# Another order for the transfers that fill the stacked score operands of a decoder layer

**Profiler page.** One profiled execution on the slowest core, in us unless ns is written; L12 is line 12 of the kernel. 1 busy time (PEld: TensorE's weight loads), 2 busy tenths in 40 slices (PEclk: granted clock), 3 DMA queues, 4 the chain that ended last, 5 costly groups with the idle time before them and its releaser, 6 DMA issues.

```text
span 1561.8 us, 23196 instructions
## 1 busy us (share of the span) xinstructions
PE 1502.6 (96%) x7991; PEld 1101.5 (71%) x7991; DVE 659.2 (42%) x1281; ACT 626.8 (40%) x957; POOL 314.7 (20%) x266
## 2 busy tenths in 40 slices
PE   7989998998999999999999999999999999999998
PEld 5777777777777788888888886444458854444786
DVE  4566665665676646752124565322110032212012
ACT  4566565665667533323224432321123322111332
POOL 5343333333356233344300000000000000000000
PEclk8999999999999999999999999999999999999999
DMA  7545344435453622223233321222222214222122
GB/s 238 156 113 129 106 104 125 118 99 132 119 155 96 231 94 84 92 94 121 81 94 94 90 88 54 93 70 81 67 68 74 77 65 149 73 75 93 48 75 94
DMA packets 67056, 160.40 MB, mean 103 GB/s; under 512 B 9670, under 2 KB 10950, under 8 KB 66958
## 3 DMA queue, kind: packets, MB, share of 16 engines
q1 hardware_dynamic: 66412, 158.44, 34.3%
q10 hardware_dynamic: 576, 1.05, 0.2%
HBM read 124.44 MB, written 8.52 MB: 85 GB/s over the span
## 4 chain that ended last, share of the span: by engine, by line
PE 90%; issue 2%; SPq 1%; DMA 1%; DVE 0%; ACT 0%; POOL 0%; POOLq 0%; DVEq 0%; ACTq 0%
PE bank L1872 25%; PE bank L757 17%; PE bank L1283 14%; PE bank L1916 12%; PE bank L1583 11%; PE bank L805 3%; PE bank L768 2%; PE bank L779 2%; DMA stack<-bias_rows 1%; SPq L276 1%; PE bank L1928 1%; PE bank L1601 0%; PE bank L877 0%; PE bank L869 0%; PE bank L1305 0%
## 5 line engine op out<-in xcount | busy, mean ns | idle before, releaser
L1872 PE MATMUL bank<-x2t_hi,gu 128*128 128x512 f16 x896 | 339.6, 379 | 0.0
L1872 PE MATMUL bank<-x2t_lo,gu 128*128 128x512 f16 x896 | 339.6, 379 | 0.0
L618 DVE CUSTOM_DVE_ANT_0 biased_scores<-bank,diagonal 128x512 f32<-128x512 f32 (+3 forms) x256 | 120.3, 488 | 162.2 <-PE bank L768 148.9
L757 PE MATMUL bank<-t_hi,w_hi 128*128 128x512 f32 x408 | 175.7, 431 | 0.3 <-POOL t_lo L422 0.3
L757 PE MATMUL bank<-t_lo,w_hi 128*128 128x512 f32 x408 | 165.7, 406 | 0.0
L757 PE MATMUL bank<-t_hi,w_lo 128*128 128x512 f32 x408 | 164.3, 403 | 0.0
L1916 PE MATMUL bank<-wd,h_hi 128*128 128x512 f32 x416 | 162.2, 390 | 0.0
L1872 PEld LDWEIGHTS bank<-x2t_hi,gu 128*128 128x128 f16 x896 | 87.7, 98 | 105.5 <-issue 0.5
L1916 PE MATMUL bank<-wd,h_lo 128*128 128x512 f32 x416 | 161.9, 389 | 0.0
L1872 PEld LDWEIGHTS bank<-x2t_lo,gu 128*128 128x128 f16 x896 | 87.7, 98 | 105.0
L1782 DVE SCALAR_TENSOR_TENSOR gated<-bank,gated 128x512 f32<-128x512 f32 x56 | 38.7, 691 | 245.4 <-PE bank L1872 245.4
(11 more groups left out here) (176 smaller groups left out, 2497.3 us busy)
## 6 DMA issues: line engine op xcount, KB each, us to landing
gu<-in_gate_up SPq DMA_DIRECT2D x56, 512.0 KB, 3.5
stack<-qk SPq DMA_DIRECT2D x192, 128.0 KB, 2.4
w_raw<-in_wqkv SPq DMA_DIRECT2D x46, 512.0 KB, 3.7
dw_raw<-in_dense SPq DMA_DIRECT2D x42, 512.0 KB, 3.5
ctx_raw<-in_ctx SPq DMA_DIRECT2D x64, 256.0 KB, 2.7
wd_raw<-in_down SPq DMA_DIRECT2D x56, 256.0 KB, 2.7
att_t_scratch<-att_t SPq DMA_DIRECT2D x16, 256.0 KB, 4.2
resid<-in_x SPq DMA_DIRECT2D x2, 2048.0 KB, 10.4
```

The costliest lines, as they stand in the source:

```text
L618: last = nc.vector.tensor_tensor_reduce(out=biased_scores[:, lo:lo + width], in0=score[k][:, lo:lo + width], in1=diagonal[:, T - width:T], ...
L757: last = nc.tensor.matmul(proj[(par + kind) % 2][:, :], w_half[a][:, kind, c, :], x_half[b][:, batch, c, :], start=(n % (3 * C) == 0), sto ...
L1872: last = nc.tensor.matmul(bank[:, :], gu[:, p, g, c, :], x2t_half[half][:, b, c, :], start=(c == 0 and half == HI), stop=(c == C - 1 and h ...
```

**Old kernel.**

| | before |
|---|---|
| median of 3 runs | 1569.76 us |
| profiled execution, its own time | 1563.48 us |
| its span | 1561.8 us |
| mean granted TensorE clock | 0.984 |
| PE busy | 1502.6 us (96%) |
| DVE busy | 659.2 us (42%) |
| ACT busy | 626.8 us (40%) |
| POOL busy | 314.7 us (20%) |
| DMA | 160.40 MB, mean 103 GB/s |

**Computes.**

```python
def attn(x, w_qkv, b_qkv, w_out, b_out):          # 32 heads of 32
    qkv = jnp.einsum('bsd,od->bso', x, w_qkv) + b_qkv
    ...
    scores = jnp.einsum('bqhd,bkhd->bhqk', q, k) * scale
    scores = scores + alibi[None, :, None, :]      # slopes[h] * (key - (S - 1))
    scores = jnp.where(causal[None, None, :, :], scores, jnp.float32(-1000000000.0))
    attn = jax.nn.softmax(scores, axis=-1)
    out = jnp.einsum('bhqk,bkhd->bqhd', attn, v).reshape(B, S, D)
    return jnp.einsum('bsd,od->bso', out, w_out) + b_out

x = _layernorm(x + attn(x, ...))
x = _layernorm(x + xattn(x, ctx, ...))             # softmax(Q K^T * scale) @ ctx
x = _layernorm(x + (silu(x @ Wg.T) * (x @ Wu.T)) @ Wd.T)
```

**Modification.** Four edits. In each unit after the first the bias rows' transfer moves ahead of the wait for the queries and keys and of the heads' transfers. In the opening only the far rows of the first buffer are sent ahead; the stores of the bias rows to DRAM and the far rows of the second buffer go behind the first unit's heads, and the wait for the far rows ahead of the bias rows is dropped. The waits for the far rows follow: TensorE now waits for each buffer's, and ScalarE waits for the second buffer's before it writes over their source. The high maxima are sent when ScalarE has made them, the low ones when VectorE has.

```diff
--- before.py
+++ after.py
@@ -262,8 +262,8 @@
 
         def place_m(u, unit_par, pair):
 
-            wait(sp, m_done, u * 2 + pair + 1)
-            for half in (HI, LO):
+            for half, made in ((HI, m_hi_done), (LO, m_done)):
+                wait(sp, made, u * 2 + pair + 1)
                 row = TOP_ROW + half
                 target = stack[row:row + 1, unit_par, 0, 2 * pair:2 * pair + 2, :]
                 sp.dma_start(target.bitcast(fp32), m_half[half][:, pair, :].bitcast(fp32)).then_inc(m_placed[pair], 16)
@@ -275,6 +275,12 @@
                 rows, to = slice(HD * j, HD * j + HD), slice(HD * r, HD * r + HD)
                 sp.dma_start(stack[to, unit_par, :, j, :].bitcast(fp32),
                              qk[rows, a:b + 1:b - a, :].bitcast(fp32)).then_inc(stacked[j], 16)
+
+        def place_far(unit_par):
+
+            for n, row in enumerate((BIAS_ROW, TOP_ROW)):
+                far_rows = prob_t[row:P, 0, T * n:T * n + T].unsqueeze(1).broadcast_to([P - row, HG, T])
+                sp.dma_start(stack[row:P, unit_par, n, :, :].bitcast(fp32), far_rows).then_inc(stack_ready, 16)
 
 
         for k, (first, end) in enumerate(FIRST_CHUNKS):
@@ -293,19 +299,12 @@
         load_x(C + 2)
         load_x(C + 3)
         sp.wait_ge(rows_done, 7)
-        for unit_par in range(2):
-            for n in range(2):
-
-                far_rows = prob_t[ROWS:P, 0, T * n:T * n + T].unsqueeze(1).broadcast_to([P - ROWS, HG, T])
-                sp.dma_start(stack[ROWS:P, unit_par, n, :, :].bitcast(fp32), far_rows).then_inc(stack_ready, 16)
+        place_far(0)
         sp.wait_ge(bias_rows_done, 2)
-        sp.wait_ge(stack_ready, 64)
         for half in (HI, LO):
 
             row = BIAS_ROW + half
             sp.dma_start(stack[row:row + 1, 0, 1, :, :].bitcast(fp32), bias_rows[half][0:HG]).then_inc(bias_in, 16)
-        for half in (HI, LO):
-            sp.dma_start(dram["bias_rows"][:, half, :, :], bias_rows[half]).then_inc(bias_rows_stored, 16)
 
         def step(s, par, batch):
             if has(s, -2):
@@ -316,6 +315,7 @@
                 for n in range(C + XR, B * C):
                     load_x(n)
                 sp.wait_ge(bias_rows_stored, 32)
+                sp.wait_ge(bias_in, 32)
             if isinstance(s, int) and s in (UNITS - 2, UNITS - 1):
 
                 if s == UNITS - 2:
@@ -330,14 +330,20 @@
             if has(s, -1):
                 place_m(s - 1, 1 - par, 0)
             if has(s, 0):
-                wait(sp, qk_done, s * 2 + 2)
-                for j in range(HG if isinstance(s, int) and s == 0 else HG - 1):
-                    stack_head(s, par, j)
                 if not (isinstance(s, int) and s == 0):
                     wait(sp, t_scored, (s - 1) * HG * 3)
                     sp.dma_start(stack[BIAS_ROW:BIAS_ROW + 2, par, 1, :, :].bitcast(fp32),
                                  dram["bias_rows"][bass.ds(s % NG, 1), :, :, :].rearrange("a n j t -> (a n) j t")
                                  ).then_inc(bias_in, 16)
+                wait(sp, qk_done, s * 2 + 2)
+                for j in range(HG if isinstance(s, int) and s == 0 else HG - 1):
+                    stack_head(s, par, j)
+                if isinstance(s, int) and s == 0:
+
+                    for half in (HI, LO):
+                        sp.dma_start(dram["bias_rows"][:, half, :, :], bias_rows[half]).then_inc(bias_rows_stored, 16)
+                    sp.wait_ge(stack_ready, 32)
+                    place_far(1)
             if works(s, 2):
                 load_w(s + 2, Q)
             if isinstance(s, int) and s == UNITS + 2:
@@ -463,6 +469,7 @@
                 if isinstance(s, int) and s == 1 and j == 2:
                     act.wait_ge(bias_rows_stored, 32)
                     act.wait_ge(bias_in, 32)
+                    act.wait_ge(stack_ready, 64)
                 if isinstance(s, int) and s == UNITS + 2 and j == 0:
 
                     nc.scalar.activation(zero[:, :], zero[:, :], ACT.Sqrt, bias=0.0, scale=0.0)
@@ -835,8 +842,9 @@
                     pe.wait_ge(stacked[j], s * 48)
                     if j == 0:
                         pe.wait_ge(bias_in, 16 * (s + 1))
-                    if opening and j == 0:
-                        pe.wait_ge(stack_ready, 64)
+                    if j == 0 and isinstance(s, int) and s <= 2:
+
+                        pe.wait_ge(stack_ready, 32 * s)
                     score_piece(h, j, 1 - par, 0)
                     score_piece(h, j, 1 - par, 1)
                 if has(s, -2 if j else -3):
```

**Predicted.** TensorE was taken as nearly always busy in attention, its only regular wait at each unit's first head. Sum: 39 + 24 + 8 - 8 = 63 us; 1569.8 - 63 = 1507 us, between 1498 and 1526 us.

**Effect.** Faster: a run takes 4.0% less time than it did.

The kernel after takes 1504.82 us (median of 4 runs, 1502.74 to 1506.72), the kernel before 1568.28 us (median of 4, 1565.93 to 1570.28): ratio 0.9596, 95% interval 0.9575 to 0.9617. That is 63.5 us less.

A forecast was written before the change was run, and what follows sets the result against it.

The forecast's parts named there:

- The waits at the first heads go whole: Attention, first head of each unit after the first: with bias rows sent first, nearly all 39.1 us of TensorE's 15 waits return.
- The strongest way to the other side: First head's transfers, behind the bias rows, land as late; waits and low clock stay, 1573 us; chance of slower 0.02.
- The clock behind the waits comes back: After each first-head wait, 4.2 us at granted clock 0.59 costs 1.7 us; about 14 of them give another 24 us.
- The opening is shorter: First unit's heads start near 23.5 us: 7 us less, plus 1 to 2 of clock; ScalarE's far-row wait may cost 2 to 3.
- The low maxima cost 5 us in the units: With no idle time, TensorE meets VectorE's low maxima at the first head, 0.3 us once now; all units some 5 us.
- The early high maxima lie off the path: Sending the high maxima early gains only some 0.3 us of queue time, off the path.

**Why the prediction was right, and which of its terms were off.**

The main cause of the measured outcome is the place of one small transfer in SyncE's queue. Before, the bias rows of each unit were sent behind nine transfers of queries and keys that take 5.97 us to issue, though they could have gone first: moved ahead, they leave 1.5 us before the first of the nine; TensorE waited for them at 15 first heads, 39.1 us in all, and often ran on at a lower clock for some 4 us. With this one transfer moved ahead and everything else as before the kernel took 1510.2 us against 1567.53; with it moved back in the changed kernel, 1556.8 us. The whole change took it from 1568.3 to 1504.8 us.

**The waits at the first heads go whole (forecast 39 us): right.** The trace after has none of them. The strongest way to the other side, that the first head's own transfers would land as late as the bias rows did, didn't come about: these start at 176.75 us after, the head's scores at 182.46 us, with no idle time before them.

**The clock behind the waits comes back (forecast 24 us): right in kind, too large.** Two things had to be true. That the low clock follows from standing still was shown with 10 useless matmuls in each gap: the transfers stayed late, the clock behind the gap rose from 0.59 to 1.00, and the kernel got 18.7 us faster. The Trainium skill, page "TensorE: Matmul & The Clock Gate", section "What's actually happening", says that the default state is throttled and that activity releases the throttle, between the two levels 1.2 and 2.4 GHz; the trace agrees, with equal matmuls starting every 0.43 us behind an empty gap and every 0.23 us otherwise. The size failed at the count. I took one stretch, 4.2 us at 0.59, as what follows the wait in 14 of the 15 units after the first. TensorE in the 4.2 us behind other waits of the kernel before (stretch, us, busy, granted clock):

```profile
118.00:122.20 4.20, 4.07 (x37) 1.00 0.46 149
147.00:151.20 4.20, 4.20 (x31) 0.59 0.47 161
...
299.10:303.30 4.20, 4.05 (x31) 0.69 0.52 177
329.30:333.50 4.20, 4.04 (x37) 1.00 0.55 184
```

Three of the 14 show no drop at all, after waits of 2.17, 2.50 and 2.04 us; four have 0.59, the other seven 0.62 to 0.70. Summed over the 14, (1 - clock) x 4.2 us is 16.9 us in this execution, not 24.

**The opening is shorter (forecast 8 us, with 2 to 3 given back because ScalarE waits for the second buffer's far rows): right in the gain; the bill is larger and has another cause.** In the profiled execution the wait for the first head fell from 9.0 to 1.7 us, and the low clock behind it, 4.8 us at 0.50, that is 2.4 us, is gone: 9.7 us saved. Given back are 4.3 us of waiting for the first low maxima and (1 - 0.59) x 4.2 = 1.7 us of low clock behind that: 6.0 us. ScalarE did stand still until the second buffer's far rows had landed, for 3.73 us, but 2.85 of them it stood still before as well. It made the high maxima 1.27 us after TensorE had turned them, instead of 0.39 us in the changed kernel with the bias rows moved back; and that held up nothing, for the high and the low half were ready at 39.25 and 39.69 us, while SyncE, busy with what it had to issue before, came to them at 40.01 and 40.74 us:

```profile
33.85 1.59 SPq L283 DMA_DIRECT2D stack<-prob_t  x2
35.48 0.56 SPq L261 DMA_DIRECT2D w_raw<-in_wqkv  x1
36.09 2.84 SPq L252 DMA_DIRECT2D x_raw<-in_x_t  x4
39.06 0.90 SPq L261 DMA_DIRECT2D w_raw<-in_wqkv  x2
40.01 0.69 SPq L269 DMA_DIRECT2D stack<-m_hi  x1
40.74 0.65 SPq L269 DMA_DIRECT2D stack<-m_lo  x1
```

Three weights of 512 KB and four inputs of 256 KB, 2.5 MB, went onto the same queue just before the two small transfers, and TensorE had the low maxima only at 48.44 us, 7.0 us after their issue ended. Over the whole kernel a transfer of 128 KB from `qk` lands in a median of 2.4 us. Before, the same loads were issued by 42.3 us and the maxima only from 48.52 us on. The Trainium skill, page "DMA: Bandwidth & Descriptors", section "Queues, rings and completion order", says that each DMA engine consumes descriptors in ring order and that the semaphore's increment lands only after every earlier write of that engine; by that rule the small transfer waits for the loads ahead of it, and the trace agrees, with a DMA share of 1.04 and 1.06 in the stretches from 40.0 to 48.4 us.

The changed kernel with the bias rows moved back, and the one with the maxima sent together, have the same opening. There TensorE waited only 2.4 and 2.3 us for the low maxima, and had them 6.2 and 5.3 us after their issue ended, but in all three kernels 7.9 to 8.5 us after the last load's issue ended, wherever the maxima themselves had been issued. In those two the clock over 4.2 us behind the first head's wait was 0.67 and 0.72, not 1.00, and TensorE came to the maxima 1.1 to 1.4 us later; so the 4.3 us, and the split of gain and bill, are those of one execution. That the loads make the wait is argued from these traces; no run took the loads away.

**The low maxima cost 5 us in the units (forecast): wrong.** I took the 0.3 us wait of the first unit for that of every unit. It stayed a single wait of 0.3 us. In full units the value matmuls stand between the scores and the flip of the maxima: VectorE's low maxima start at 184.65 us and take 0.27 us, and TensorE comes to the turned scores at 185.22 us. The first unit has no values, and there alone TensorE comes too early. (The flip is the small matmul by which TensorE turns the maxima of a pair of heads into rows, twice a unit.)

**The early high maxima lie off the path: right within 2 us.** With them sent together again the changed kernel took 1506.7 us.

**Not foreseen:** TensorE now waits 3.4 us near the end of attention (0.3 before) for GpSimd's low half of an input chunk. GpSimd has there two splits of 3.65 and 3.61 us on top of its masks, and the units come faster; the kernel in which only the bias rows moved has the same wait of 3.4 us. Behind it the clock is 0.62 over 4.2 us, 1.6 us more.

The sum in the traces: to the second flip, 60.19 us before and 54.09 us after, 6.1 us; from there to the last flip, 445.6 us before and 393.6 us after, 52.0 us. Of these 52.0, the 14 waits are 35.9 us and the clock 16.9 us, and the new wait near the end takes back 3.1 us and its clock 1.6 us; 3.9 us are not assigned.

That the forecast of 63 met the measured 63.5 us so closely is partly luck. The clock was put 7 us above what the trace shows, and the new wait (4.7 us with its clock) was not foreseen; against that, the 5 us for the low maxima were never paid, and the measured difference counts from the median of before, 4.8 us above the profiled execution. Part of those 4.8 us may be clock too: the profiled execution has a mean clock of 0.984, eight other runs of the kernel before 0.980 to 0.984, and the filled gaps gave back about 22 us of clock by the medians. So for a median run the 24 us were probably less than 7 us too large; no trace of such a run shows it.

The order edit and the opening's do not simply add: alone 57.3 us and 10.7 us, together 63.5. Of the 4.5 us between, 3.2 are unit 1's wait, which either takes away.

**What to carry to other kernels.**

On a queue that issues in program order, look for each transfer when its own inputs are ready and when its consumer waits for it, and send ahead what is ready early and waited for first; here 16 KB sent 6 us too late cost 39 us of waits and about 17 us of clock. Count the second price stretch by stretch, since it doesn't follow every wait, and try useless work in the gap when the two prices must be told apart. When transfers are moved out of an opening, look at what bulk they are now in front of or behind: small ones behind 2.5 MB of loads were there only 5 to 7 us after their issue, and in the profiled execution 6.0 of 9.7 us went back.

**What the runs showed of the hardware that I had not expected.**

The granted clock fell behind some waits and not behind others of the same length. Of the 14 waits from unit 2 on, 2.04 to 3.33 us long, 11 were followed by a mean clock of 0.59 to 0.70 over 4.2 us and 3 by 1.00; a wait of 2.50 us had 0.59 behind it once and 1.00 once. A wait of 3.17 us at unit 1 had 1.00. In the opening of the changed kernels, waits of 1.49 and 1.85 us were followed by 0.72 and 0.67, one of 1.74 us by 1.00. The length of the wait alone does not tell which.

Matmuls that compute nothing of use made a kernel faster: 150 of them, 2.43 us for each ten, in gaps of about 2.6 us, brought 18.7 us (1548.8 us against 1567.53).
